# Eight expert blocks routed from the first eight tiles and run while the last tokens are routed

## The edit

Tiles 0 to 7 (images 0 to 3) are routed by themselves while the last images and the text are in attention. Whatever their tokens pick, 2048 pairs over 8 experts fill at least 8 blocks; the first 8 full ones are numbered 0 to 7, with their rows read from a second copy of these tiles, and all other blocks are numbered from 8. TensorE starts on block 0 once the last rows are normalised. The rest of the routing (picks, ranks, one-hots in four parts of 9 pairs, experts and indices of the 35 other blocks) is put between the steps of blocks 0 to 4. The constants are made earlier, the expert biases are loaded right behind w1, and w1 and w2 have a semaphore each. `early_ranks`, `late_ranks`, `late_pick`, `late_experts` and `late_index` hold the arithmetic of before for their part, with a term that moves pairs past the full blocks.

```diff
+    ET, EB = 8, 8
+    NL = NBLK - EB
+    assert -(-(TOP * ET * P - E * (P - 1)) // P) >= EB
...
             load_w1(sp, W1_LATE)
+            sp.dma_start(b1_sb, b1).then_inc(s_lw1, 16)
             load_w2(sp, W2_KEYS, E - 1)
...
+            sp.wait_ge(s_lg, B + 1)
+            sp.dma_start(b2_bc, b2.broadcast_to([P, E * D])).then_inc(s_b2, 16)
...
+        def gather_rows(pool, n):
+            if n >= 2:
+                pool.wait_ge(s_xgt, n - 1)
+            nc.gpsimd.indirect_dma_start(xg[:, n % 2, :], None, n2_early if n < EB else n2_dram,
+                                         bass.IndirectOffsetOnAxis(gather_idx[:, n:n + 1], 0)
+                                         ).then_inc(s_xg[n % 2], 16)
...
-            pool.wait_ge(s_idx, 1)
-            pool.wait_ge(s_n2st, 16 * (B + 1))
-            for n in range(3):
-                gather(n)
+            gather(2)
             pool.wait_ge(s_idx, 3)
             pool.wait_ge(s_wst, 16)
+            pool.wait_ge(s_lg, B + 1)
             weights_for(0)
             weights_for(1)
             pool.wait_ge(s_acc, 16 * (B + 1))
-            pool.wait_ge(s_gb, 32)
             for n in range(NBLK):
+                if n + 3 == EB:
+                    pool.wait_ge(s_idx, 6)
+                    pool.wait_ge(s_n2st, 16 * (B + 1))
                 if n + 3 < NBLK:
                     gather(n + 3)
                 scatter(n)
+                if n + 2 == EB:
+                    pool.wait_ge(s_wst, 32)
                 if n + 2 < NBLK:
                     weights_for(n + 2)
-                if n < TILES // IT:
-                    add_beta(n * IT)
+                if n == 3:
+                    pool.wait_ge(s_gb, 32)
+                if n >= 3 and n - 3 < TILES // IT:
+                    add_beta((n - 3) * IT)
...
-            act.wait_ge(s_idx, 1)
             rows_t(0, True)
+            act.wait_ge(s_n2t, B + 1)
+            nc.scalar.activation(n_t[:].rearrange("p k n -> p (k n)"), b_misc[:], ACT.Copy).then_inc(s_n2te, 1)
             rows_t(1, False)
             hidden(0, 0, True)
             rows_t(2, False)
             hidden(1, 1, True)
-            with act.Fori(1, NBLK // 2) as i:
+            act.wait_ge(s_dl, 2)
+            nc.scalar.activation(margin[:, TILES:2 * TILES], margin[:, 0:TILES], ACT.Exp).then_inc(s_de, 1)
+            for n in range(2, EB):
+                rows_t(n + 1, False)
+                hidden(n, n % 2, False)
+            with act.Fori(EB // 2, NBLK // 2) as i:
...
+        def hot(dve, slot_hot, blk_hot, slot, blk, b0, nb, n0, n):
+            if slot_hot is not None:
+                nc.vector.tensor_tensor(slot_hot, iota[:, None, :].broadcast_to([P, n, P]),
+                                        slot[:, :, None].broadcast_to([P, n, P]), ALU.is_equal)
+            nc.vector.tensor_tensor(blk_hot[:, :, 0, :], iota[:, None, b0:b0 + nb].broadcast_to([P, n, nb]),
+                                    blk[:, :, None].broadcast_to([P, n, nb]), ALU.is_equal)
             dve.drain()
+            nc.vector.tensor_scalar(blk_hot[:, :, 1, :], blk_hot[:, :, 0, :], pcol, None, ALU.mult)
             dve.drain()
+            nc.vector.tensor_tensor(blk_hot[:, :, 0, :], blk_hot[:, :, 0, :],
+                                    iota[:, n0 + 1:n0 + n + 1, None].broadcast_to([P, n, nb]), ALU.mult).then_inc(s_hot, 1)
...
+            def late_hot(c):
+                if c >= 2:
+                    dve.wait_ge(s_ip, c)
+                n0 = c * HQ
+                hot(dve, hot_slot[:, c % 2], hot_blk[:, c % 2], small[:, n0:n0 + HQ],
+                    small[:, TOP * TILES + n0:TOP * TILES + n0 + HQ], EB, NL, n0, HQ)
...
+            dve.wait_ge(s_lw1, 16 * (E + 1))
             weights_of(0, 0, True)
             weights_of(1, 1, True)
+            dve.wait_ge(s_lg, B + 1)
+            for i in range(IT):
+                last = nc.vector.tensor_tensor(logit[:, B * IT + i, :], b_misc[:, i * E:i * E + E], br_bc[:], ALU.add)
+            last.then_inc(s_lge, 1)
+            late_pick()
+            weights_of(2, 0, False)
+            late_ranks()
+            late_weights()
             dve.wait_ge(s_b2, 16)
-            weights_of(2, 0, False)
             rows_out(0, 0, True)
             weights_of(3, 1, False)
+            late_hot(0)
             rows_out(1, 1, True)
-            with dve.Fori(1, (NBLK - 3) // 2) as i:
+            weights_of(4, 0, False)
+            late_hot(1)
+            rows_out(2, 0, False)
+            weights_of(5, 1, False)
+            late_hot(2)
+            late_hot(3)
+            rows_out(3, 1, False)
+            weights_of(6, 0, False)
+            late_experts()
+            late_index()
+            rows_out(4, 0, False)
+            for n in range(5, EB):
+                weights_of(n + 2, n % 2, False)
+                rows_out(n, n % 2, False)
+            dve.wait_ge(s_blk, 2)
+            with dve.Fori(EB // 2, (NBLK - 3) // 2) as i:
...
-        def tail_pe(pe):
-            pe.wait_ge(s_oh, 1)
-            nc.tensor.matmul(pref_ps, tmp[4][:, 0:P], tmp[9], start=True, stop=True)
-            nc.tensor.matmul(tot_ps, ones[:], tmp[9], start=True, stop=True).then_inc(s_dp, 1)
-            pe.wait_ge(s_slot, 1)
-            idle_products(10)
-            pe.wait_ge(s_ip, 1)
-            N = TOP * TILES
-            for n in range(N):
-                last = nc.tensor.matmul(idx_ps, one_slot[:, n, :], one_blk[:, n, :, :], start=(n == 0), stop=(n == N - 1))
-            last.then_inc(s_ip, 1)
-            idle_products(21)
+        def tail_pe(pe, transposes):
+            def late_prefix():
+                pe.wait_ge(s_oh, 2)
+                nc.tensor.matmul(pref_ps, tri, tmp[2], start=True, stop=True)
+                nc.tensor.matmul(tot_ps, ones[:], tmp[2], start=True, stop=True).then_inc(s_dp, 1)
+            def late_rows(c):
+                pe.wait_ge(s_hot, c + 2)
+                for n in range(HQ):
+                    last = nc.tensor.matmul(idx_ps, hot_slot[:, c % 2, n, :], hot_blk[:, c % 2, n, :, :],
+                                            start=(c == n == 0), stop=(c == 3 and n == HQ - 1), skip_group_check=True)
+                last.then_inc(s_ip, 1)
...
+                if isinstance(n, int) and n == 1:
+                    pe.wait_ge(s_lge, B)
...
             rows_t(0, 0)
+            idle_products(10)
+            pe.wait_ge(s_n2, B + 1)
+            transposes(n1, b_misc).then_inc(s_n2t, 1)
+            idle_products(14)
             up(0, 0, True)
+            pe.wait_ge(s_n2te, B + 1)
+            for i in range(IT):
+                for k in range(DC):
+                    last = nc.tensor.matmul(b_misc[:, i * E:i * E + E], n_t[:, k, i * P:i * P + P], wr_sb[:, k, :],
+                                            start=(k == 0), stop=(k == DC - 1))
+            last.then_inc(s_lg, 1)
             rows_t(1, 1)
             up(1, 1, True)
             rows_t(2, 0)
+            late_prefix()
+            pe.wait_ge(s_lw2, 16 * E)
             down(0, 0, True)
-            up(2, 0, False)
-            rows_t(3, 1)
-            down(1, 1, True)
-            with pe.Fori(1, (NBLK - 3) // 2) as i:
+            for n in range(1, EB):
+                up(n + 1, 1 - n % 2, False)
+                if n in (2, 3):
+                    late_rows(n - 2)
+                if n == 4:
+                    late_rows(2)
+                    late_rows(3)
+                rows_t(n + 2, n % 2)
+                if n + 2 == EB:
+                    pe.wait_ge(s_blk, 2)
+                down(n, n % 2, n == 1)
+            with pe.Fori(EB // 2, (NBLK - 3) // 2) as i:
...
+                if b < ET // IT:
+                    sp.dma_start(n2_early[b * (IT * P):(b + 1) * (IT * P), :].rearrange("(i p) d -> p i d", p=P), n2
+                                 ).then_inc(s_n2e, 16)
...
+                if b == B - 2:
+                    pool.wait_ge(s_idx, 1)
+                    pool.wait_ge(s_n2e, 16 * (ET // IT))
+                    gather_rows(pool, 0)
+                    gather_rows(pool, 1)
...
+                elif b + 2 == B:
+                    early_first()
+                else:
+                    early_second()
...
+            def early_slots(c):
+                if c == 0:
+                    dve.wait_ge(s_nt, B + 1)
+                pairs = slice(4 * c, 4 * c + 4)
+                nc.vector.tensor_tensor(hot_slot_e[:, pairs], iota[:, None, :].broadcast_to([P, 4, P]),
+                                        small_e[:, pairs, None].broadcast_to([P, 4, P]), ALU.is_equal)
+            def early_blocks():
+                hot(dve, None, hot_blk_e, None, small_e[:, TOP * ET:2 * TOP * ET], 0, EB, 0, TOP * ET)
...
+            early_ranks()
             context(B - 1, 0, 0)
             text_maxima(0, 0)
             context(B - 1, 0, 1)
...
                     text_sums(b - 1, 1)
                     if b == 1:
                         context(B - 1, 1, 1)
+                    if b <= 4:
```

(141 more changed lines are left out.)

287 lines of the change are left out of this document (159 added, 128 removed).

## The program it belongs to

```python
logits = jnp.einsum('bsd,ed->bse', tgt, Wr) + br
top_v, top_i = jax.lax.top_k(logits, 2)
top_w = jax.nn.softmax(top_v, axis=-1)
router_w = jnp.sum(jax.nn.one_hot(top_i, n_exp) * top_w[..., None], axis=-2)
h = jax.nn.relu(jnp.einsum('bsd,efd->bsef', tgt, W1) + b1)      # D = 256, F = 1024
o = jnp.einsum('bsef,edf->bsed', h, W2) + b2
return _layer_norm(tgt + jnp.einsum('bsed,bse->bsd', o, router_w), gamma, beta)
```

## The kernel as it stood

| | |
|---|---|
| median of 3 runs | 692.9 us |
| profiled execution, its own time | 686.7 us |
| its span in the profile | 684.6 us |
| mean granted clock | 0.954 |
| TensorE busy | 598.7 us (87%) |
| VectorE busy | 345.5 us (50%) |
| GpSimd busy | 266.9 us (39%) |

### Its profile

One profiled execution on the slowest core, in us unless ns is written; L12 is line 12 of the kernel. 1 busy time (PEld: TensorE's weight loads), 2 busy tenths in 40 slices (PEclk: granted clock), 3 DMA queues, 4 the chain that ended last, 5 costly groups with the idle time before them and its releaser, 6 DMA issues.

```text
span 684.6 us, 17942 instructions
## 1 busy us (share of the span) xinstructions
PE 598.7 (87%) x6986; PEld 500.9 (73%) x6987; DVE 345.5 (50%) x698; ACT 280.5 (41%) x709; POOL 266.9 (39%) x324
## 2 busy tenths in 40 slices
PE   8789999999998898833999999999999999999700
PEld 6556677676676675433899999999999999999600
DVE  4567688877887766538423223223223232232155
ACT  2765757667445245500232332432423323323123
POOL 6110201101021025510466775545546555555347
PEclk9999999999999999975999999999999999999955
DMA  7776574756210622493212212221222212222143
GB/s 235 276 239 205 178 259 135 278 188 216 74 49 11 269 98 123 156 375 105 93 24 38 38 32 37 38 38 31 38 39 32 40 35 38 39 31 39 20 151 129
DMA packets 36663, 76.52 MB, mean 112 GB/s; under 512 B 6176, under 2 KB 24800, under 8 KB 34432
## 3 DMA queue, kind: packets, MB, share of 16 engines
q1 hardware_dynamic: 26880, 64.17, 26.9%
q0 software_dynamic: 9728, 11.56, 10.4%
HBM read 62.98 MB, written 12.73 MB: 111 GB/s over the span
## 4 chain that ended last, share of the span: by engine, by line
PE 68%; DVE 8%; ACT 7%; issue 5%; DMA 4%; POOLq 2%; DVEq 2%; POOL 2%; SPq 1%; ACTq 0%
PE quad L737 23%; PE bank L748 21%; ACT region L992 3%; DMA region<-table 3%; PE bank L1550 2%; PE bank L1428 2%; DVE work L1162 2%; PE bank L1528 2%; ACT region L960 2%; PE quad L1501 2%; PE quad L1468 2%; PE bank L726 1%; PE quad L1438 1%; PE bank L1541 1%; ACT scratch L982 1%
## 5 line engine op out<-in xcount | busy, mean ns | idle before, releaser
L737 PEld LDWEIGHTS quad<-work,scratch 128*128 128x128 f32 x1376 | 160.3, 192 | 3.6 <-ACT work L474 1.5
L737 PE MATMUL quad<-work,scratch 128*128 128x128 f32 x1376 | 160.8, 275 | 1.0 <-ACT work L474 1.0
L748 PE MATMUL bank<-region,work 128*128 x688 | 155.5, 379 | 0.0
L748 PEld LDWEIGHTS bank<-region,work 128*128 128x128 f32 x688 | 127.4, 190 | 15.6
L422 POOL DMA_INDIRECT sum_rows<-work x43 | 85.7, 1992 | 112.1 <-DVE work L655 109.1
L652 DVE TENSOR_TENSOR work<-bank,work 128x256 f32<-128x256 f32 x43 | 18.3, 425 | 179.0 <-PE bank L748 179.0
L474 ACT ACTIVATE work<-bank 128x256 f32<-128x256 f32 x43 | 16.5, 384 | 221.3 <-PE bank L726 221.3
L482 ACT ACTIVATE work<-quad,scratch 128x128 f32<-128x128 f32 x344 | 93.4, 391 | 4.6 <-PE quad L737 4.6
L1162 DVE TENSOR_REDUCE work<-quad 128x4 f32<-128x1024 f32 (+1 forms) x48 | 56.5, 1220 | 17.7 <-PE quad L1464 14.8
L960 ACT ACTIVATE region<-region 128x1000 f32<-128x1000 f32 x52 | 53.8, 1040 | 15.5 <-DMA region<-table 15.3
L992 ACT ACTIVATE region<-quad 128x1024 f32<-128x1024 f32 x48 | 46.7, 1029 | 31.6 <-PE quad L1501 30.1
(11 more groups left out here) (223 smaller groups left out, 827.5 us busy)
## 6 DMA issues: line engine op xcount, KB each, us to landing
region<-table SPq DMA_DIRECT2D x64, 500.0 KB, 4.7
region<-w SPq DMA_DIRECT2D x16, 1024.0 KB, 8.8
region<-sum_rows SPq DMA_DIRECT2D x9, 256.0 KB, 5.3
work<-x_patches SPq DMA_DIRECT2D x8, 256.0 KB, 4.9
n_rows<-region SPq DMA_DIRECT2D x8, 256.0 KB, 3.3
sum_rows<-region SPq DMA_DIRECT2D x8, 256.0 KB, 3.8
out<-region SPq DMA_DIRECT2D x8, 256.0 KB, 2.3
work<-b SPq DMA_DIRECT2D x1, 1024.0 KB, 5.3
```

The lines of the kernel that those rows point to most:

```text
L737: last = nc.tensor.matmul(hid[par][c // 4][:, c % 4 * P:c % 4 * P + P], w1_cur[:, par, k, c * P:c * P + P], xg_t[:, k, :], start=(k == 0), ...
L748: last = nc.tensor.matmul(y_ps[par][:, 0:D], h_t[:, par, c, :], w2_sb[:, e, c, :], start=(c == 0), stop=(c == FC - 1))
```

## Expected

The prediction took a serial VectorE routing stretch between text attention and the expert blocks as the bound, with TensorE the bound behind it. 26 - 1.6 - 2 - 5 = about 17 us gained, 692.9 to 676 us, range 665 to 687.

## On the chip

The edit saved 0.76% of the run time.

Over 16 executions of each, the median went from 691.39 to 684.19 us; the ratio of their times is 0.9924, 95% interval 0.9897 to 0.9951, so the change is worth 5.3 us (3.4 to 7.1; 0.76% of 691.4). Some executions of a kernel run in a slower state, over 1.5% above its fastest one, and the ratios here leave them out where the medians hold all. The forecast was 17.

What follows compares the result with a forecast made beforehand.

Steps and rivals of the forecast that it cites:

- The idle routing stretch: Between text attention and the expert blocks: first down projection at about 315 instead of 341.6 us, 26 us gained.
- what is paid for it: In text attention and between blocks: costs of 1.6, 2 and 5 us, set against the 26 us gained.
- 5 in text attention: Text attention: some 12 us of early routing on VectorE, of which 5 us counted as delay.
- 1.6 us of products: Between the blocks: index products now placed there cost 1.6 us.
- 2 of waits: Blocks 5 to 8: TensorE waits an estimated 2 us for late pairs' one-hots, experts and indices, fitted between VectorE's weight copies.
- The prediction's strongest way to the other side: Text attention and block 8: early work delays 12 us, late index chain another 15; about 694 us.

## Looking back

### Why the prediction was wrong

**The idle routing stretch was read rightly.** The forecast was that the first down projection would no longer wait for the whole routing and gain 26 us. From the transposes of the last rows, where their router begins, to the first down projection it is 16.2 us instead of 43.5, a gain of 27.4 by the means of two profiles of each kernel. The profile before had shown it: 12.01 us of TensorE work in 300 to 330 us.

**The step that failed is what is paid for it: 8.6 us forecast (5 in text attention, 1.6 + 2 between the blocks), some 24 measured in the profiles.** The main cause of the small gain is that the early and late routing steps on VectorE make TensorE wait at two places, and that TensorE's granted clock falls to half there. The clock in the stretch that took in the work was no term of the forecast, and it is the largest single part: some 9 us in text attention.

*Text attention* was to grow by 5 us. At full clock it did: with 30 filler products, whose results nothing reads, put into both kernels to hold the clock at 1.00, text attention took 51.5 us in the kernel after and 46.7 in the kernel before, 4.8 more. (The 5 us had been guessed from a stretch of 250 to 300 us in which TensorE was busy 40.84 of 50; the last 9.5 us of it lie behind text attention, and up to 290 us TensorE was busy 35.5 of 40.) But without fillers the kernel after ran it at half clock. In 265 to 270 us TensorE was busy 3.08 us of 5 (4.74 in the kernel before), and what follows is slower at the same shape: a four-product transpose took 1.11 us instead of 0.66:

```profile
264.18 0.66 PE L1933 MATMUL bank<-ident,scratch 128*128 128x128 f32 x4 [0.66 <-POOL scratch L1088]
265.83 0.41 PE L1946 MATMUL bank<-ident,scratch 128*128 128x128 f32 x2 [0.99 <-DVE h_all L1361]
...
268.09 0.54 PE L1964 MATMUL bank<-region 128*32 128x64 f32 x16 [1.08 <-ACT region L1205]
268.56 1.11 PE L1933 MATMUL bank<-ident,scratch 128*128 128x128 f32 x4
```

The granted clock then reads 0.50 up to 305 us, so the stage took 56.4 and 55.9 us in two profiles against 42.3 and 42.3: 14 us, 5 by the steps and some 9 by the clock, an estimate: the 30 fillers cost 4.4 us of their own in the kernel before, so at full clock without them the stage would take 51.5 - 4.4 = 47.1 us. The Trainium skill ("TensorE: Matmul & The Clock Gate", Part 1: The HAM clock gate) says that the array runs at one of two levels, 1.2 or 2.4 GHz, and that recent activity decides which; the trace agrees on the levels, 0.50 and 1.00 are what it shows over whole stretches. With the early routing left out of text attention, and fixed lists in its place, the kernel took 679.3 us, 10 less by the ratios, and text attention 46.4 us. Even then the clock fell, from 287 us on, and the stage was 4.1 us longer than in the kernel before. So what is shown is that the early steps bring the fall forward and not that they alone make it; why it falls at all with them left out stays open.

*Between the blocks* the forecast had 1.6 us of products and 2 of waits; measured are 11.4 and 9.6 us in two profiles. The products are as forecast. The waits were mis-sized because VectorE was looked at alone. Its steps for the late pairs delay the row scaling of blocks 0 and 4; GpSimd's scatter waits for that scaling, the gathers of blocks 4 and 8 stand behind it in GpSimd's queue, and TensorE waits 1.28 and 2.13 us for them in the first profile, each time with 1.8 us more for the half clock that follows (0.78 and 2.00 us in the second, the clock falling behind the latter only). Moving three of VectorE's steps ahead (the scaling of block 0 and of block 4, the weight copy of block 3) and the late indices ahead of the late experts took 5.3 us off this stretch (3.6 by the second profile), and the kernel to 681.1 us, 5.4 less by the ratios.

**The account closes in the profiles, and only in part in the times.** 27.4 - 13.9 - 10.5 leaves 3.0 us; with 0.6 us more ahead of the last transposes and 0.8 ahead of text attention the profiled spans differ by 1.5 us (means of two). The timed executions gain 5.3. Both profiled executions of the kernel after (688.1 and 687.5 us) lie above its median of 684.2, and their mean clock, 0.937 and 0.935, below the usual 0.942 of the others. Part of this can lie ahead of the change: in six profiles of kernels that are the same up to there, text attention began at 249.2 us where the clock in 20 to 60 us read 1.00, at 250.2 to 250.5 where it read 0.93 to 0.96, and at 252.2 and 252.4 where it read 0.88. Text attention itself took 55.4 to 56.4 us in all four of them without fillers, one of which was of an execution at its kernel's median (681.5 and 681.1 us); so the half clock there belongs to the usual execution too. Where the rest lies stays open.

**Both losses repaired bring most of the forecast gain.** With the fillers and the new order together the kernel took 677.8 us, 13.3 below before, where 17 had been forecast for the change. The prediction's strongest way to the other side was that the early steps delay text attention in full, by 12 us, and the late index lists hold up block 8 and its gather by another 15, which would give 694 us. It had named the right two places, where 14 and 10 to 11 us were measured, and was given too little weight; but in text attention the steps alone delay by 5 us, and the clock, which it did not name, makes the rest. That the time lies inside the forecast range of 665 to 687 is no merit of the sum: the gain was a third of the one forecast, and a change within 1% had been given a chance of 0.10.

### What to carry to other kernels

Work moved from an idle stretch into a busy one is free only if no engine there hands on its steps to TensorE: look at the share of TensorE in the stretch that receives it (4 of 5 us here), and price a fall of the clock, which here cost about twice what the added steps did (some 9 us against 4.8). When steps are put between the stages of a pipeline, follow each one through the queues behind it (VectorE's scaling, GpSimd's scatter, then the next gather), not only on its own engine, and put first the step on which another engine's queue waits. A few filler products in such a stage, put in the kernel before too for their own cost, show whether the clock is the loss.

### What the runs showed of the hardware

In text attention the clock fell after waits of about a microsecond each (0.66, 0.99 and 1.08 us within 5 us), with TensorE busy 3.08 of 5 us, and then read 0.50 for 37 us (268 to 305) in which TensorE was busy 36.35. Nor does one wait decide it. With the early routing left out, TensorE waited 1.28 us ahead of a product at 284.8 us and the clock fell 2 us later, a four-product transpose taking 1.11 us instead of 0.66:

```profile
284.83 0.43 PE L1954 MATMUL bank<-region 128*32 128x64 f32 x16 [1.28 <-DVE work L1576]
285.19 0.66 PE L1923 MATMUL bank<-ident,scratch 128*128 128x128 f32 x4
...
287.01 1.11 PE L1923 MATMUL bank<-ident,scratch 128*128 128x128 f32 x4
```

The kernel before has the same wait, and its clock held:

```profile
278.26 0.43 PE L1701 MATMUL bank<-region 128*32 128x64 f32 x16 [1.28 <-DVE work L1327]
...
280.33 0.66 PE L1670 MATMUL bank<-ident,scratch 128*128 128x128 f32 x4
```

Tiny VectorE steps took 1.0 to 1.8 us when a GpSimd instruction ran beside them. In the kernel after, a step of 128x8 elements takes 1.01 us, and one behind it, when GpSimd is done, 0.17 (with the scaling of blocks 0 and 4 moved ahead, a step of 128x35 took 1.77 us where the kernel after has 0.25):

```profile
262.90 1.01 DVE L1510 TENSOR_SCALAR scratch<-scratch 128x8 f32<-128x8 f32 x1
...
264.26 0.17 DVE L1514 TENSOR_TENSOR work<-scratch,work 128x8 f32<-128x8 f32 x1
```

GpSimd meanwhile, and 4 us later with no such step beside it:

```profile
262.47 1.66 POOL L1088 TENSOR_TENSOR scratch<-scratch,rsum 128x512 f32<-128x512 f32 x2 [0.84 <-DVE rsum L1550]
...
266.50 1.29 POOL L1088 TENSOR_TENSOR scratch<-scratch,rsum 128x512 f32<-128x512 f32 x2 [2.38 <-DVE rsum L1550]
```

The Trainium skill ("SBUF — State Buffer", SBUF: two separate sides) says that GpSimd and certain VectorE instructions share a port pair, which one instruction holds for its whole length while the other waits; the trace agrees in kind, with 0.8 us more for the one and 0.4 us more for the other. How much of the 4.8 us of the early steps comes from this was not tried.
